# Two ends of a pipelined attention and expert kernel: first and last turns in a new order, the bias on VectorE, two copies on GpSimd

## The chip, the cores and the metric

The kernel runs on one core of a Trainium2 chip. The metric is the device time of one execution in microseconds (us). The kernel before was timed three times: 1186.36, 1189.77 and 1192.18 us, median 1189.77.

## What is computed

4096 tokens of 256 numbers pass a cross attention over a context of 64 numbers per token (16 heads, causal, sequences of 64) and then a layer of 2048 tiny experts:

```python
x = x + tanh(g_xattn) * cross_attention(layernorm(x), ctx)
h = silu(layernorm(x) @ W_up.T + b_up) @ W_down.T + b_down        # 256 -> 1024 -> 128
q = h @ W_q.T                                                      # 2 halves x 8 heads x 64
sim = einsum(q, keys); scores, idx = top_k(sim, 8)                 # of 45 keys, for each half and head
sc, pk = top_k(all 64 sums of the two halves, 8); expert = 45 * ix + iy
z = silu(h . down_embed[expert] * softmax(sc))                     # 64 slots for each token
x = x + tanh(g_ffn) * sum(z * up_embed[expert])
```

## The kernel before

The tokens are cut into 32 tiles of 128. The work is a pipeline of 36 turns. In turn i five stages work on five tiles: L loads tile i and normalises it, A is the attention of tile i-1, Fw is the dense part of the expert layer for tile i-2 (hidden layer, similarities, products z with all 2048 experts, search of the best keys), B decodes the found expert numbers of tile i-3, and Ct (below: the gather and scatter of tile i-4) takes the products of the chosen experts out of z and adds up the rows of up_embed. So turns 2 and 3 have a tile in Fw but none in Ct, turn 4 is the first with all five, turn 33 the first without A, turn 34 has B and Ct alone, turn 35 only Ct. Each engine has its own program, in which every turn is written out in one order by hand; engines wait for each other by semaphores that count tiles (`T.wait` waits for the tile's own event, `T.free` for that of the tile before). An instruction that waits holds up everything behind it on its engine.

The chosen experts are found by one-hot matrices. r_h holds the low 7 bits of the expert numbers; SyncE writes them to `expert_rows` in memory and reads them back to all 128 partitions (`hot_rT`, two transfers of 1 MB); VectorE compares them with the number of the partition (`hot_T`, L675); SyncE transposes the result into `hot_r`. The gather (L977, `gather`) multiplies the one-hot columns of `hot_rT` with z in three bf16 parts: z's upper half, `zl` and `zll`, both made by GpSimd (L388, L367; `rest` is zll). VectorE takes the column by `hot_c` (L791), sums (`picked`, `zs`, `zp`), ScalarE takes a hyperbolic tangent (`zt`), VectorE splits the result u in three bf16 parts and forms `uc` (`coef_parts`, L683); the scatter (L998) brings them to `coef`, and the output product (L1235) multiplies with up_embed. `residual` (L748) adds the result to x1k, which SyncE stores.

In a turn with Ct, ScalarE reads the hidden layer from PSUM with a silu and its bias at once. In turns 2 and 3 it takes another way: `up_bias` (L452) writes hidden + bias to a buffer, `up_tanh` (L459) takes tanh of half of it, and VectorE multiplies (`up_silu`, L696).

The decoding of tile T on VectorE (`decode`): the 8 + 8 index searches (`key_numbers`, L734) give `topi`; ScalarE copies these to `top_rep` with each one repeated 8 times (`repeat_top`); VectorE shifts and casts the positions (`ab_i`, `ab_h`), forms the difference to the best (`dif`, from which ScalarE takes the exponentials `ex` of the softmax, `expert_exp`), compares positions (`eq`, L765), multiplies with `top_rep` (L769) and sums up to r_h (L785). `gates_of_slots` (L711 to L720) makes the softmax and `sm_in`; TensorE transposes it (`slots_T`), ScalarE copies it (`slots_sm`).

## Time and profile before

| | us |
|---|---|
| median of three runs | 1189.77 |
| lowest, highest | 1186.36, 1192.18 |
| the profiled execution, its time | 1183.55 |
| its span, first to last instruction | 1181.8 |

| engine | busy us | share of the span |
|---|---|---|
| TensorE matmul (PE) | 1126.3 | 95% |
| TensorE weight load (PEld) | 1010.2 | 85% |
| VectorE (DVE) | 995.5 | 84% |
| ScalarE (ACT) | 758.6 | 64% |
| GpSimd (POOL) | 331.9 | 28% |

The mean granted clock of TensorE over the span is 0.984 of full speed. The matmuls of one engine overlap a little and their ends are modelled. In rows of a timeline the first number is the start in us from the begin of the span, the second the time from there to the end of the last instruction of the group; in brackets stands the idle time of that engine before it and what ended it.

### The profile page before, as it was taken

What the parts mean: (1) busy time and instruction counts of PE and PEld (TensorE: products, weight loads), DVE (VectorE), ACT (ScalarE), POOL (GpSimd) and SP (SyncE); (2) the same over time, 40 slices, a digit from 0 to 9 for tenths busy, and PEclk for the clock granted to TensorE, in tenths of its full rate; (3) what the DMA queues carried; (4) which work ended last, traced back from release to release, by engine and by line L of the source; (5) the groups of instructions that cost most, each with busy time, mean ns of one, the idle gap of its engine ahead of it and who ended that gap; (6) DMA issues with size and microseconds to landing.
All of it is one profiled execution on the core that took longest, in us unless ns stands there. A gap on an engine that the chain in (4) does not pass through costs nothing. (4 is left out here: it accounts for less than half of the span.)

```text
span 1181.8 us, 47571 instructions
## 1 busy us (share of the span) xinstructions
PE 1126.3 (95%) x18940; PEld 1010.2 (85%) x18940; DVE 995.5 (84%) x4238; ACT 758.6 (64%) x2602; POOL 331.9 (28%) x149
## 2 busy tenths in 40 slices
PE   6886999999999999999999999999999999999768
PEld 4666888999989899898889899898989988898767
DVE  3378888989888898888888898888989888898894
ACT  5676766667776666777666677766667776666311
POOL 4041333232233323223332322333232233322300
PEclk9998999999999999999999999999999999999879
DMA  9034655654565565456466545755654565564372
GB/s 220 20 93 132 156 114 128 155 128 127 133 156 125 117 156 129 124 134 156 103 139 155 122 119 147 155 108 135 150 128 123 142 156 94 148 149 115 109 175 56
DMA packets 304947, 154.51 MB, mean 131 GB/s; under 512 B 282735, under 2 KB 295895, under 8 KB 296535
## 3 DMA queue, kind: packets, MB, share of 16 engines
q1 hardware_dynamic: 304727, 151.47, 53.4%
q8 instruction: 151, 2.47, 0.9%
q14 instruction: 69, 0.57, 0.1%
HBM read 79.62 MB, written 4.72 MB: 71 GB/s over the span
## 5 line engine op out<-in xcount | busy, mean ns | idle before, releaser
L1235 PE MATMUL bank<-ue,coef 128*128 128x256 f32 x1024 | 233.5, 382 | 1.4 <-ACT coef L434 1.4
L1235 PEld LDWEIGHTS bank<-ue,coef 128*128 128x128 f32 x1024 | 191.4, 192 | 25.5 <-ACT coef L434 1.6
L375 POOL TENSOR_TENSOR rstd<-veps,minus_half 128x1 f32<-128x1 f32 x32 | 67.9, 2123 | 454.7 <-DVE veps L877 454.7
L367 POOL TENSOR_TENSOR zll<-zl 128x2048 bf16<-128x2048 f32 x32 | 115.7, 3616 | 238.2 <-DVE r_h L785 238.1
L977 PEld LDWEIGHTS bank<-z,hot_rT 128*128 128x128 bf16 x1984 | 150.3, 96 | 22.8 <-issue 22.8
L998 PE MATMUL bank<-uc,hot_r 128*128 128x32 bf16 x5952 | 155.9, 177 | 8.0 <-issue 7.5
L998 PEld LDWEIGHTS bank<-uc,hot_r 128*128 128x128 bf16 x5952 | 152.5, 96 | 12.9 <-issue 9.6
L977 PE MATMUL bank<-z,hot_rT 128*128 128x32 bf16 x1984 | 156.3, 177 | 1.6 <-DVE picked L662 1.6
L481 ACT ACTIVATE P<-bank,smax 128x64 f32<-128x64 f32 x512 | 151.8, 347 | 6.6 <-DVE smax L690 3.8
L977 PE MATMUL bank<-zl,hot_rT 128*128 128x32 bf16 x1984 | 155.5, 176 | 0.0
L977 PE MATMUL bank<-zll,hot_rT 128*128 128x32 bf16 x1984 | 155.5, 177 | 0.0
L977 PEld LDWEIGHTS bank<-zl,hot_rT 128*128 128x128 bf16 x1984 | 150.8, 96 | 0.1
L977 PEld LDWEIGHTS bank<-zll,hot_rT 128*128 128x128 bf16 x1984 | 150.6, 96 | 0.0
L434 ACT ACTIVATE coef<-bank 128x512 f32<-128x512 f32 x128 | 76.4, 597 | 95.4 <-PE bank L998 95.4
L683 DVE TENSOR_TENSOR uc<-hot_c,u_h 64x1024 bf16<-64x1024 bf16 x192 | 131.6, 685 | 3.3
L1044 PEld LDWEIGHTS bank<-hT,deT 128*128 128x128 f32 x1024 | 122.0, 192 | 8.0 <-ACT hT L583 0.9
L662 DVE TENSOR_TENSOR picked<-bank,hot_c 64x256 f32<-64x256 f32 x256 | 108.1, 422 | 23.2 <-PE bank L977 11.9
L388 POOL TENSOR_TENSOR zl<-z 128x2048 f32<-128x2048 f32 x32 | 116.1, 3629 | 39.3 <-DVE xn L907 20.4
L1044 PE MATMUL bank<-hT,deT 128*128 128x128 f32 x1024 | 125.2, 275 | 0.5 <-ACT hT L583 0.5
L1011 PE MATMUL bank<-xn2T,WupT 128*128 128x128 f32 x1024 | 124.9, 275 | 0.0
L1011 PEld LDWEIGHTS bank<-xn2T,WupT 128*128 128x128 f32 x1024 | 121.6, 192 | 2.5 <-issue 0.8
L481 ACT ACTIVATION_READ_ACCUMULATOR P<-bank,smax 128x1 f32 x512 | 123.5, 241 | 0.0
(161 smaller groups left out, 2209.4 us busy)
## 6 DMA issues: line engine op xcount, KB each, us to landing
hot_rT<-expert_rows SPq DMA_DIRECT2D x62, 1024.0 KB, 6.3
xt<-in_x SPq DMA_DIRECT2D x32, 128.0 KB, 2.4
out<-x1k SPq DMA_DIRECT2D x32, 128.0 KB, 2.1
ct<-in_ctx SPq DMA_DIRECT2D x32, 64.0 KB, 2.3
ue<-in_L_ffn_up_embed SPq DMA_DIRECT2D x1, 2048.0 KB, 13.9
z<-in_L_ffn_W_up SPq DMA_DIRECT2D x1, 1024.0 KB, 7.5
expert_rows<-r_h SPq DMA_DIRECT2D x64, 8.0 KB, 1.8
WupT<-expert_rows SPq DMA_DIRECT2D x1, 1024.0 KB, 4.7
```

The costliest lines, as they stand in the source:

```text
L367: nc.gpsimd.tensor_tensor(zll[:, zs, :, :], zl[:, zs, :, :], top_half(zl[:, zs, :, :]), ALU.subtract).then_inc(S["zll_ok"], 1)
L375: nc.gpsimd.tensor_tensor(rstd[:, :], veps[:, :], minus_half[:, :], ALU.pow).then_inc(S["rstd_ok"], 1)
L388: nc.gpsimd.tensor_tensor(zl[:, 1 - side, :, :], z[:, 1 - side, :, :], top_half(z[:, 1 - side, :, :]), ALU.subtract).then_inc(S["zl_ok"], 1)
L434: nc.scalar.activation(dst, src, ACT.Copy, scale=scale).then_inc(S[done], 1)
L481: last = nc.scalar.activation(P[:, h, :], bS[half][:, SEQ * n:SEQ * n + SEQ], ACT.Exp, bias=smax[:, h:h + 1], accum_out=rsum[:, h:h + 1])
L662: last = nc.vector.tensor_tensor(picked[rows, k % 2, :, :], (late_gather_banks if Ct.late else gather_banks)[k][rows, :].rearrange("s (q h ...
L683: last = nc.vector.tensor_tensor(uc[rows, n, :, C * half:C * half + C].rearrange("s q (c b) -> s q c b", b=2), hot_c[rows, :, :].rearrange ...
L977: last = mm(bank[:, 32 * (q - 16 * k):32 * (q - 16 * k) + 32], (last_rT_parts if T.last else hot_rT_parts)[k // 2][:, q % (Q // 2), :], pa ...
L998: last = mm(bank[:, 32 * (q - 16 * k):32 * (q - 16 * k) + 32], (last_r_parts if Ct.last else hot_r_parts)[k // 2][:, q % (Q // 2), :], uc[ ...
L1011: last = mm(bank[:, 128 * m:128 * m + 128], WupT[:, k, 128 * c:128 * c + 128], xn2T[:, k, :], start=(k == 0), stop=(k == 1))
L1044: last = mm(bS[n % 2][:, 128 * m:128 * m + 128], deT[:, R * c:R * c + R], hT[:, :], start=True, stop=True)
L1235: last = mm(bG0[:, 0:DM], coef[:, c, :, :].rearrange("r h q -> r (h q)"), ue[:, c, :], start=(c == 0), stop=(c == C - 1))
```

## The change

It changes the order of the turns at both ends and moves two kinds of work to other engines. The turns 5 to 32 keep their order.

- Turns 2 and 3 get a program of their own on VectorE, ScalarE and TensorE (`early`). `up_bias` is one VectorE addition per half instead of four ScalarE instructions. The exponentials of both halves come one after the other; the hidden product is made in two halves (`hidden(0)`, `hidden(1)`), the second behind the attention, in the bank bT. The last part of z is copied by ScalarE at the begin of the next turn (`z_part`, tiles 0 and 1). The key weights (KEYS) are copied by VectorE. The decoding of tile 0 is split in `decode_keys` and `decode_picked`.
- `repeat_top` of tiles 0 and 1 is a GpSimd copy (turns 3 and 4). GpSimd makes zl and zll of tile 0 one after the other; zl of tile 1 waits for the second comparison of tile 0.
- Turn 33: TensorE gathers two parts of tile 29, makes the hidden product, gathers the other two, then the similarities; the gather of tile 30 moves from turn 34 to turn 33, ahead of the output product of tile 29. VectorE makes the gates between zp and u, and hot_T and hot_c of tile 30 ahead of the best keys. ScalarE takes the exponentials of tile 30 before the hidden layer. zll of tile 31 waits for r_h of tile 31.
- Turns 34 and 35: the gates of tile 31 likewise; ScalarE keeps x1 behind the coefficients; SyncE stores tile 29 behind the row transfers of tile 31.

```diff
 # SyncE
+                    if B.last:
+                        store(Tile(sp, Ct.t - 1), side)
                     B.free("g_pe3" if B.last else "w_pe3")
...
-                if Ct:
+                if Ct and not (Fw and Fw.last):
+                    store(Ct, 1 - side)
 # GpSimd
+            def repeat_top(T):
+                T.wait("top_i")
+                T.free("pick_ok")
+                nc.gpsimd.tensor_copy(top_rep[:, :, :, :], topi[:, :, :].rearrange("p l a -> p a l").unsqueeze(3).to_broadcast([128, K8, 2 * RH, K8])).then_inc(S["rep_ok"], 1)
...
-                if B and not B.last:
+                if B and B.t == 1:
+                    repeat_top(B)
+                if B and B.t > 0:
                     B.wait("rh_ok")
                     rest(B, side)
                 if L:
...
+                if B and B.t == 0:
+                    repeat_top(B)
...
+                    if B and B.t == 0:
+                        B.wait("hotrT1")
                     nc.gpsimd.tensor_tensor(zl[:, 1 - side, :, :], ...
-                    if Fw.last:
+                    if Fw.t == 0:
                         rest(Fw, 1 - side)
 # ScalarE
+                def early():
+                    masked_keys()
+                    values(0)
+                    values(1)
+                    up_tanh(0)
+                    if B:
+                        keep_x1()
+                    exps(0)
+                    exps(1)
+                    probs_T(0)
+                    probs_T(1)
+                    inverses()
+                    up_tanh(1)
+                    turned_inverses()
+                    hidden()
+                    if B:
+                        expert_exp(B)
+                    similarities(0)
+                    similarities(1)
+                    z_copy(0)
+                    z_copy(1)
+                    if B:
+                        slots_sm()
+                    z_copy(2)
+                    normed()
...
+                if A and Fw and Fw.t in (1, 2):
+                    z_part(Tile(act, Fw.t - 1), side, 3)
...
-                if B and Ct and not B.last:
-                    repeat_top(B)
+                if B and 1 < B.t < TILES - 1:
+                    repeat_top(B)
...
+                if Fw and Fw.last:
+                    expert_exp(B)
 # VectorE
+                def up_bias(n):
+                    if Fw.t == 0:
+                        dve.wait_ge(S["small_in"], 64)
+                    Fw.wait(f"up_pe{n}")
+                    nc.vector.tensor_tensor(up_pre_fill[:, 4 * n:4 * n + 4, :], bG[n][:, :].rearrange("p (a t) -> p a t", a=4),
+                                            bup_sb[:, 4 * n:4 * n + 4].unsqueeze(2).to_broadcast([128, 4, TILE]), ALU.add).then_inc(S[f"pre{n}"], 1)
...
+                def early():
+                    up_bias(0)
+                    if B:
+                        key_numbers(B, side, range(RH))
+                    scores_max(0)
+                    scores_max(1)
+                    statistics()
+                    up_bias(1)
+                    up_silu(0)
+                    if Fw.t == 0:
+                        for n in KEYS:
+                            copy_weights(dve, n)
+                    if B:
+                        key_numbers(B, side, range(RH, 2 * RH))
+                        decode_keys(B)
+                    norm()
+                    row_sums()
+                    if Fw.t == 0:
+                        ...
+                    if B:
+                        decode_picked(B)
+                    up_silu(1)
+                    attended()
+                    if B:
+                        gates_of_slots()
+                    statistics2()
+                    norm2()
+                    best_keys()
+                    if B:
+                        hot_T(0)
+                        hot_T(1)
+                    best_sums(range(RH))
+                    best_numbers()
+                    if B:
+                        key_numbers(Fw, 1 - side, range(RH))
...
+                if B and Ct and not A:
+                    gates_of_slots()
...
+                if Fw and Fw.last:
+                    hot_T(0)
+                    hot_T(1)
+                    columns(B, side)
 # TensorE
+                def early():
+                    queries()
+                    up(0)
+                    values()
+                    scores()
+                    up(1)
+                    if Fw.t == 0:
+                        Fw.wait("pre0")
+                        Fw.wait("pre1")
+                        for n in KEYS:
+                            transpose_weights(n)
+                    probs_T(0)
+                    hidden(0)
+                    if Fw.t == 0:
+                        keys_by_queries()
+                    probs_T(1)
+                    attend()
+                    hidden(1)
+                    output()
+                    if Fw.t == 0:
+                        pe.wait_ge(S["simw_done"], 1)
+                    similarity(0)
+                    similarity(1)
+                    dense(0)
+                    dense(1)
+                    if B:
+                        slots_T()
+                    dense(2)
+                    normed_T()
+                    inputs_T(L, 1 - side)
+                    dense(3)
...
-                    for k in range(1, 4):
+                    for k in range(1, 4 if A else 2):
                         gather(Ct, cs, k)
...
+                if Fw and Fw.last:
+                    gather(Ct, cs, 2)
+                    gather(Ct, cs, 3)
+                    similarity(0)
+                    similarity(1)
...
+                if Fw and Fw.last:
+                    for k in range(4):
+                        gather(B, side, k)
```

## Rows read from the trace of the kernel before

**Rows 1.** Stretches, turns 2, 3, 4, 7, 33, 34: us, busy (instructions), clock, DMA

```profile
29.70:55.40 25.70, 20.88 (x213) 17.57 (x212) 7.30 (x23) 17.95 (x71) 1.22 (x2) 1.00 0.07 19
55.40:80.10 24.70, 19.79 (x175) 16.49 (x173) 18.04 (x108) 19.82 (x76) 8.94 (x4) 0.93 0.25 89
80.10:124.40 44.30, 34.39 (x583) 30.16 (x584) 40.45 (x174) 23.80 (x81) 13.34 (x5) 0.88 0.57 123
159.80:194.20 34.40, 34.40 (x592) 31.05 (x591) 30.01 (x129) 23.64 (x82) 9.75 (x5) 1.00 0.55 132
...
1091.90:1133.90 42.00, 32.77 (x515) 30.05 (x515) 36.49 (x146) 14.65 (x32) 11.41 (x4) 0.84 0.49 120
1133.90:1166.40 32.50, 23.26 (x616) 21.51 (x614) 27.57 (x66) 3.97 (x11) 0.00 (x0) 0.84 0.68 156
```

**Rows 2.** Timeline of ScalarE in turn 2

```profile
34.69 1.20 ACT L452 ACTIVATE coef<-bank,bup_sb 128x128 f32<-128x128 f32 x4
...
37.98 0.31 ACT L481 ACTIVATE P<-bank,smax 128x64 f32<-128x64 f32 x1 [0.65 <-DVE smax L690]
...
40.31 1.18 ACT L452 ACTIVATE coef<-bank,bup_sb 128x128 f32<-128x128 f32 x4
```

**Rows 3.** Timeline of VectorE and TensorE in turn 3

```profile
60.10 0.07 DVE L734 MATCH_VALUE_LOAD topi<-top,sims 128x8 f32 x1
...
62.89 0.67 DVE L696 SCALAR_TENSOR_TENSOR up_act<-up_act,coef 128x512 f32<-128x512 f32 x1
...
68.42 0.20 DVE L785 CAST r_h<-rc_i 128x64 bf16<-128x64 uint32 x1
...
71.74 2.05 PE L1044 MATMUL bank<-hT,deT 128*128 128x128 f32 x16
```

**Rows 4.** Timeline of ScalarE, TensorE and VectorE in turn 4

```profile
93.91 1.06 ACT L434 ACTIVATE top_rep<-topi 128x1024 bf16<-128x1024 uint32 x1 [10.11 <-DVE topi L734]
...
97.40 0.64 PE L1027 MATMUL bank<-causal,ident_h 64*64 64x512 bf16 x2 [9.55 <-issue]
...
100.78 1.29 DVE L690 TENSOR_REDUCE smax<-bank 128x8 f32<-128x512 f32 x2 [2.29 <-PE bank L1032]
```

**Rows 5.** The tile hot_rT over the whole run: duration ns min/median/max

```profile
L675 DVE TENSOR_SCALAR hot_rT<-hot_rT,p_iota x62: 1274/1278/4620, 82.0 to 1125.3; 128x4096 bf16<-128x4096 bf16 x62
```

**Rows 6.** Timeline of GpSimd, begin of the run and turn 3

```profile
9.31 0.29 POOL L421 CAST ident_h<-ident 128x128 bf16<-128x128 f32 x1
...
15.05 1.02 POOL L424 IOTA a_iota<- 128x1024 bf16 x1
...
57.48 3.60 POOL L388 TENSOR_TENSOR zl<-z 128x2048 f32<-128x2048 f32 x1 [3.02 <-DVE sums L705]
```

**Rows 7.** DMA issues by line: count, KB each, median us to landing

```profile
hot_rT<-expert_rows SPq DMA_DIRECT2D x62, 1024.0 KB, 6.3
```

**Rows 8.** Timeline of VectorE and TensorE in turns 33 and 34

```profile
1108.58 0.22 DVE L835 SCALAR_TENSOR_TENSOR u<-zt,zp 128x64 f32<-128x64 f32 x1 [2.61 <-ACT zt L589]
...
1116.89 3.57 DVE L716 CAST sm_in<-rc_i 128x128 f32<-128x128 uint32 x1
1120.38 3.75 DVE L720 TENSOR_TENSOR sm_in<-ex,exr 128x64 f32<-128x64 f32 x2
...
1137.08 1.75 DVE L662 TENSOR_TENSOR picked<-bank,hot_c 64x256 f32<-64x256 f32 x4
...
1148.17 4.21 DVE L683 TENSOR_TENSOR uc<-hot_c,u_h 64x1024 bf16<-64x1024 bf16 x6
...
1124.28 0.66 PE L1058 MATMUL bank<-ident,sm_in 128*128 128x128 f32 x2 [4.86 <-DVE sm_in L720]
1124.73 9.21 PE L1235 MATMUL bank<-ue,coef 128*128 128x256 f32 x32
...
1145.31 0.66 PE L1058 MATMUL bank<-ident,sm_in 128*128 128x128 f32 x2 [6.56 <-DVE sm_in L720]
...
1159.26 7.17 PE L1235 MATMUL bank<-ue,coef 128*128 128x256 f32 x32 [0.69 <-ACT coef L434]
```

More of the change, by code:

```diff
@@ L592, in turn @@
                     probs_T(1)
[L593 to L598 removed]
+                    inverses()
                 if Fw:
@@ L616, in turn @@
                         keep_x1()
-                if B and B.last:
+                if B and not A:
                     slots_sm()
@@ L632, in turn @@
                 if A:
[L633 to L635 removed]
+                    normed()
             start(act, turn, 0)
@@ new lines, in turn @@
+                if Fw and not Ct:
+                    early()
+                    return
+                if A and not Fw:
+                    inputs_T(A, side)
+                if Fw and Ct:
+                    up(0)
+                if A:
+                    queries()
+                if Fw and Ct:
+                    up(1)
+                if A:
+                    values()
+                if Ct and not Ct.late:
+                    gather(Ct, cs, 0)
+                if A:
+                    scores()
@@ new lines, in turn @@
+                if A and not Fw:
+                    transpose_weights(WO)
+                    for n in WUP[:2]:
+                        transpose_weights(n)
+                if Ct and not Ct.late:
+                    for k in range(1, 4 if A else 2):
+                        gather(Ct, cs, k)
+                if A and not (Fw and Ct):
+                    probs_T(0)
+                if A and not Fw:
+                    for n in WUP[2:]:
+                        transpose_weights(n)
+                if Fw:
+                    hidden(0)
+                    hidden(1)
```

344 lines of the change are left out of this document (153 added, 191 removed).

## The prediction

> **What bounds the kernel now.** I read the turns first, as stretches of the whole run [rows 1], then the timeline of each engine inside the turns that the change touches, and last what the engines waited for there. In a full turn TensorE is busy for 34.40 of 34.40 us: 28 of the 36 turns run at that rate, and nothing in them is edited apart from where the helpers stand in the text. The turns at both ends are not full. Turns 2 and 3 keep TensorE busy for 20.88 of 25.70 and 19.79 of 24.70 us, turn 4 for 34.39 of 44.30, turn 33 for 32.77 of 42.00 and turn 34 for 23.26 of 32.50. Whatever the change is worth is in these five turns, and each microsecond saved there comes off the end one for one, since the full turns between them are TensorE's.
>
> In turn 2 the wait that ends last is ScalarE's. It adds the bias itself (1.20 and 1.18 us), and the second of these stands between the two halves of the exponentials; the first half begins at 37.98, after waiting for the row maxima [rows 2]. In turn 4 ScalarE's repeat of the tops waits 10.11 us for VectorE's indices; the masked keys stand behind it, so TensorE's scores come 9.55 us late, and VectorE then waits 2.29 us for them [rows 4]. VectorE had lost time before that: one of its comparisons over hot_rT took 4.62 us where the median is 1.28 [rows 5], which is the one that fell beside GpSimd's zl (3.60 where nothing is in its way [rows 6]). In turn 33 TensorE waits 4.86 us for the gates of the slots, because two of VectorE's small instructions took 3.57 and 3.75 us while GpSimd ran zl and zll back to back; the output product behind the wait took 9.21 us where the next one takes 7.17, at a mean granted clock of 0.84 in that turn, so partly at the lower level of 1.2 GHz. Turn 34 has one more wait of 6.56 us [rows 1, 8].
>
> **Turn 2.** ScalarE loses both bias groups. VectorE gets two additions of 128x512 from PSUM with one small operand; no row has that form, so I bound it by the multiply-add of 128x512 (0.67 us [rows 3]) from below nothing (VectorE stands idle ahead of it) to 0.69 plus a tenth, and take 0.67. Both fall into VectorE's idle time. The maxima no longer stand behind the first up_silu: the scores end at 36.3, half a maximum (0.65) follows, and the first half can begin at 37.0 instead of 37.98: -1.0. The second half no longer has the bias (1.18) and the hyperbolic tangent (about 0.6) ahead of it: -1.8. VectorE's two copies of the keys, ScalarE's before, and the products of keys with queries go under the exponentials. The tail behind the second half keeps its length, as the tangent, the second half of the hidden product, the output projection and the normalisation follow each other as before. Sum for turn 2: -2.8 us.
>
> **Turn 3.** The same edits free ScalarE, but now tile 0's decoding stands in VectorE's queue ahead of the second up_silu, and the hidden product waits for that. From the start of the turn to the end of the scores I keep the 6.5 us of the timeline. Then VectorE: maxima 1.29 [rows 4], statistics 0.8, bias 0.67, up_silu 0.67, the second eight index searches. Sixteen of these go from 60.10 to 62.89, so eight are 1.4 us [rows 3]. That is 4.8. The searches release GpSimd's copy. GpSimd has no copy of that shape: iota of the same output (128x1024 bf16) took 1.02, and the cast of 128x128 took 0.29, eight times which is 2.3 [rows 6]. I take 1.6, between them. By [rows 5, 8] a cast or an operation on two tiles in SBUF waits until GpSimd has finished, so I let VectorE's cast, difference and comparison follow the copy instead of running under it. All decoding is 3.8 us: from 62.89 to the end of r_h at 68.62, less the multiply-add and the maxima [rows 3, 4]; 0.2 of it are two shifts ahead of the copy, 1.0 the held cast, difference and comparison, 2.6 the rest up to r_h. Normalisation and reciprocal stand in between (0.5), up_silu follows (0.7): 1.6 + 3.8 + 0.5 + 0.7 = 6.6. From there half the hidden product 1.1, output 1.0, similarities 1.4, two dense products 2.05 [rows 3], and on ScalarE a copy of z 0.6, the slots 0.9 and a copy of z 0.6 before xn2T, less 0.4 that overlap: 7.2. 6.5 + 4.8 + 6.6 + 7.2 = 25.1 against 24.7 [rows 1]: +0.4 us. The zl and zll of tile 0, now one after the other (2 x 3.60 [rows 6]), begin with ScalarE's late copy of z and end as the statistics end; in front of them stand searches and maxima, which waited for GpSimd nowhere in the trace. zl of tile 1 waits for the last comparison, so these are 2.5 us and not 5.9.
>
> The rule that speaks against the edit is in the Trainium skill, SBUF — State Buffer, section "Who interferes with whom": a VectorE instruction with two SBUF inputs, or in a two-port mode, and a GpSimd instruction that reads SBUF exclude each other for a whole instruction. By it the two copies hold up the decoding, as I count; without it the sum would be 2.4 us better. The trace agrees: 4.62 against 1.28 us [rows 5].
>
> **Turn 4.** From the start of the turn to the maxima it is 100.78 - 80.1 = 20.7 us now [rows 1, 4]. VectorE's queue then becomes the path. Its best keys begin about 2.0 us before the turn instead of 0.6 (-1.4); the comparisons lose the wait for GpSimd (4.62 - 1.28 = -3.3 [rows 5]); the 2.29 us of waiting for scores is gone [rows 4], as ScalarE goes straight on to the masked keys and the scores are done some 6 us before VectorE comes to them; decoding up to the picking costs 0.2 + 1.6 + 1.0 behind GpSimd's copy instead of 1.2 (+1.6). Sum -5.4. TensorE stands idle for some 4.5 us instead of 9.55 and starts again at the lower clock level, as it does at 97.40 now; with the third gather waiting for VectorE I add back 0.4. So -5.0 for turn 4, and -2.8 + 0.4 - 5.0 = -7.4 us for the beginning. The broadcast of tile 0's row numbers is issued some 2.4 us after r_h and takes 6.3 to land [rows 7]; r_h comes 8 to 9 us before VectorE is through with best keys, so it is covered, but by less than 1 us; what it is late goes on this path.
>
> **Turns 33 and 34.** The exponential of tile 30 moves ahead of the hidden product, and the gates go between zp and u. The 2.61 us in front of u [rows 8] become 0.75 of gates and some slack: -1.6 for the coefficients. The gates run before zl of tile 31, which waits for best keys, so the 3.57 and 3.75 go back to tenths, 0.6 together by an estimate from the 0.67 for 128x512 [rows 3]: -6.7 on VectorE. r_h of tile 31 comes 8 us earlier. On TensorE tile 30's gather fills what was idle, and the output product of tile 29 follows without a gap, 7.17 instead of 9.21. It ends at 1129.6 instead of 1133.9. VectorE's residual waits for this product and stands ahead of tile 30's gathered parts, which therefore begin at 1130.1 instead of 1137.08 [rows 8]: -7.0, the smaller of the two gains. From there 5.7 to zp, 0.75 gates, 1.3 for u, 2.5 comparisons (2 x 1.28 [rows 5]), 4.2 coefficients: 1144.5. The coefficients end at 1152.4 now (1148.17 and 4.21 [rows 8]). With tile 31's gather ending just before, the scatter begins 8.0 us earlier. What follows (scatter, output, scatter, output) is unchanged. The store of tile 29 behind tile 31's rows on the DMA queue costs nothing, since nobody waits for it until its buffer is written again. Sum for the end: -8.0.
>
> **The sum.** -7.4 - 8.0 = -15.4 us. The profiled execution took 1183.55 us (span 1181.8 and 1.75 around it), so 1168.2 by it. It is 6.2 us under the median of the runs, 1189.77; the difference is taken from the median: **1174.5 us**, -1.3%. Half a per cent (5.9 us) is about what can be told from no change here.
>
> **Rivals.** A, the copies do not hold up VectorE: 2 x 1.2 us more gain, 1172.0. For it: VectorE's first two shifts may keep ahead of GpSimd; against it: [rows 5, 8].
> B, the copies are dear: every microsecond above 1.6 is paid in turn 3 and in turn 4. At 3.6, the time of zl with twice the elements and two inputs, the gain is 4 us smaller: 1178.5. The Trainium skill, GPSIMD Engine Reference, section "Performance pitfalls for Q7 kernels", has 2.9 cycles for each element where a read steps over more than 8 bytes; the lists lie 32 bytes apart, and an estimate from it is 1024 x 2.9 / 1.2 GHz = 2.5 us, which gives 1176.3. No run so far shows it.
> C, the end gives only what TensorE's own row says, 1133.9 to 1129.6, because VectorE or a lower clock after the new idle stretch (1129.6 to 1139) takes back the rest: -4.3 instead of -8.0, 1178.2. For it: this wait is longer than the 6.56 us of now [rows 8].
> D, nothing measurable: VectorE's queue, now with bias, keys and decoding, takes back all of turns 3 and 4, and C holds too: -2.8 - 2.0 = 1185 or above. Against it: VectorE is busy 7.30 of 25.70 and 18.04 of 24.70 us there [rows 1].
> E, slower: GpSimd's broadcast copy runs element by element. Two copies eat the 15.4 us from 1.6 + 7.7 = 9.3 us each, 9 ns for an element; at 12 us each it is 1195. Against it: 1 us for as many outputs [rows 6].
>
> **How the numbers follow.** My forecast 0.58, A 0.10, B 0.12, C 0.10, D 0.06, E 0.04. Everything but D and E is faster by over 0.5%: 0.90, 0.06, 0.04. The terms alone move by about 2 us at the beginning (the copy from 1.0 to 2.3 is -1.2 to +1.4) and 2 us at the end, the median itself by 3 (1186.36 to 1192.18). With A, B and C inside, the range is 1166 to 1184.
>
> **What would show it.** Right: full turns stay at 34.4; turn 2 near 22.9 us, turn 3 near 25, turn 4 near 39; ScalarE has no long wait in turn 4; GpSimd's top_rep near 1.6 us with a cast of VectorE as long beside it; hot_rT comparisons all near 1.28; no sm_in over 0.4; output product of tile 29 near 7.2; from it a TensorE wait of 9 to 10 us in turn 34. Wrong: a top_rep of 4 us or more, VectorE waiting for the broadcast in turn 3, gates that wait for the exponential, or TensorE held at the lower level through the last scatter.

## The result, and the profile after

The changed kernel takes 1172.45 us (median of 4 runs, 1168.46 to 1175.43) against 1188.07 us before (median of 4, 1185.00 to 1192.18). The ratio is 0.9862, with a 95% interval of 0.9832 to 0.9892. The forecast was 1174.5 us, in a range of 1166 to 1184. The total was right. The sum behind it was not right term by term.

The profiled execution of the changed kernel took 1174.19 us, with a span of 1172.5. Its stretches, to set beside [rows 1] (turns 2, 3, 4, 33, 34; us, busy time and instructions of TensorE, its weight loads, VectorE, ScalarE, GpSimd, then clock, DMA share, GB/s):

```profile
28.90:51.90 23.00, 19.78 (x208) 16.95 (x207) 10.87 (x38) 15.07 (x61) 1.10 (x2) 1.00 0.17 50
51.90:77.90 26.00, 20.56 (x175) 17.03 (x174) 20.86 (x110) 16.85 (x69) 9.30 (x5) 0.87 0.22 83
77.90:116.10 38.20, 34.61 (x589) 31.63 (x589) 35.39 (x161) 23.26 (x83) 13.39 (x6) 0.91 0.66 144
1087.80:1125.70 37.90, 34.40 (x702) 32.08 (x701) 32.10 (x154) 14.72 (x32) 10.32 (x4) 0.95 0.66 145
1125.70:1157.10 31.40, 20.52 (x426) 18.31 (x427) 24.94 (x57) 3.86 (x11) 1.08 (x1) 0.73 0.62 141
```

Cut by ScalarE's copy of xn2T, which opens each turn, the difference of the two profiled executions (9.4 us) is made up as follows.

| stretch | before | after | difference | forecast |
|---|---|---|---|---|
| up to turn 2 | 29.71 | 28.93 | -0.8 | 0 |
| turn 2 | 25.73 | 22.96 | -2.8 | -2.8 |
| turn 3 | 24.69 | 25.96 | +1.3 | +0.4 |
| turn 4 | 44.33 | 38.23 | -6.1 | -5.0 |
| 28 full turns, 5 to 32 | 967.5 | 971.7 | +4.3 | 0 |
| turn 33 to the end | 89.9 | 84.7 | -5.2 | -8.0 |

The first row and the fifth turned out to differ from execution to execution: over all 14 profiled kernels the start of turn 2 lies between 28.9 and 30.8, and the same full turns take 964.1 to 974.1 (leaving out the one kernel that edits them). One profile cannot be read more finely than that.

**Turn 2.** ScalarE's exponentials begin 7.36 us after the start of the turn (36.29 - 28.93), where it was 8.27 [rows 2], and no bias interrupts them.

```profile
34.97 0.63 ACT L465 ACTIVATE up_act<-coef 128x512 f32<-128x512 f32 x1
36.29 0.31 ACT L487 ACTIVATE P<-bank,smax 128x64 f32<-128x64 f32 x1 [0.68 <-DVE smax L735]
```

**Turn 3.** GpSimd's copy, VectorE's cast beside it, and TensorE behind the second multiply-add. The answers to [rows 3, 6]:

```profile
63.14 1.04 POOL L372 CAST top_rep<-topi 128x1024 bf16<-128x1024 uint32 x1 [1.84 <-DVE topi L786]
```

```profile
63.30 0.95 DVE L814 CAST ab_h<-ab_i 128x128 bf16<-128x128 uint32 x1
...
67.76 0.20 DVE L843 CAST r_h<-rc_i 128x64 bf16<-128x64 uint32 x1
67.87 0.69 DVE L748 SCALAR_TENSOR_TENSOR up_act<-up_act,coef 128x512 f32<-128x512 f32 x1
```

```profile
68.61 2.07 PE L1237 MATMUL bank<-up_act,WdT 128*128 128x128 f32 x8 [2.15 <-DVE up_act L748]
70.47 1.91 PE L1201 MATMUL bank<-WoT,oT 128*128 128x256 f32 x4
72.18 2.07 PE L1157 MATMUL bank<-simW,hT 128*128 128x360 f32 x4
```

The copy took 1.04 us, not the 1.6 of the sum. The cast is held up until the copy ends (0.95; it takes 0.23 where GpSimd makes no copy, as shown below). TensorE waited 2.15 us, the granted clock fell to 0.50 in that wait, and what followed ran at the lower level: the half of the hidden product takes 2.07 us against 1.06 in turn 2.

**Turn 4.** Comparisons and scores no longer wait [rows 4, 5]. TensorE's wait shrinks from 9.55 to 2.91 us, now in front of a gather:

```profile
L720 DVE TENSOR_SCALAR hot_rT<-hot_rT,p_iota x4: 1278/1280/1280, 77.2 to 110.0; 128x4096 bf16<-128x4096 bf16 x4
```

```profile
91.20 1.29 DVE L735 TENSOR_REDUCE smax<-bank 128x8 f32<-128x512 f32 x2
```

```profile
91.31 0.18 PE L1082 MATMUL bank<-z,hot_rT 128*128 128x32 bf16 x1 [2.91 <-DVE picked L707]
```

**The end.** VectorE in turn 33: the gates take tenths of a microsecond, and u follows without a wait. TensorE from tile 29's output product on. Set them beside [rows 8]:

```profile
1102.33 0.36 DVE L772 TENSOR_TENSOR sm_in<-ex,exr 128x64 f32<-128x64 f32 x2
1102.61 0.21 DVE L977 SCALAR_TENSOR_TENSOR u<-zt,zp 128x64 f32<-128x64 f32 x1
```

```profile
1118.55 7.15 PE L1380 MATMUL bank<-ue,coef 128*128 128x256 f32 x32
1132.70 0.66 PE L1163 MATMUL bank<-ident,sm_in 128*128 128x128 f32 x2 [7.01 <-DVE sm_in L772]
...
1140.54 2.65 PE L1103 MATMUL bank<-uc,hot_r 128*128 128x32 bf16 x100 [0.24 <-issue]
1144.45 2.57 PE L1103 MATMUL bank<-uc,hot_r 128*128 128x32 bf16 x92 [1.26 <-issue]
1147.71 9.37 PE L1380 MATMUL bank<-ue,coef 128*128 128x256 f32 x32 [0.69 <-ACT coef L449]
...
1162.56 7.17 PE L1380 MATMUL bank<-ue,coef 128*128 128x256 f32 x32 [0.69 <-ACT coef L449]
```

Tile 30's scatter begins 52.7 us after the start of turn 33; before it was 60.7, so up to there the 8.0 us of the forecast are there. Then they are partly lost. TensorE pauses 1.26 us in the middle of the scatter, after 100 of its 192 products. The program waits only ahead of each group of 48 products (ahead of the 1st, 49th, 97th and 145th), so none of its waits stands there. The output product behind the scatter takes 9.37 us instead of 7.17. (`<-issue` in a row means only that the profile shows nothing that ended the idle time.) The stretches around the pause (scatter, pause, rest of the scatter, start and rest of the output product), with the granted clock behind the busy times:

```profile
1140.50:1143.10 2.60, 2.56 (x100) 2.58 (x100) 2.42 (x6) 0.60 (x1) 0.00 (x0) 1.00 1.60 186
1143.10:1144.40 1.30, 0.09 (x4) 0.00 (x0) 1.16 (x3) 0.60 (x1) 0.00 (x0) 1.00 0.53 114
1144.50:1147.00 2.50, 2.50 (x92) 2.41 (x92) 2.17 (x6) 0.60 (x1) 0.00 (x0) 0.67 1.27 290
1147.70:1152.00 4.30, 4.29 (x10) 3.49 (x11) 3.67 (x9) 0.40 (x2) 0.00 (x0) 0.50 0.00 0
1152.40:1157.00 4.60, 4.60 (x26) 3.96 (x25) 1.19 (x2) 0.00 (x0) 0.00 (x0) 1.00 0.01 4
```

The clock is at 1.00 (2.4 GHz) up to the pause, falls behind it, and is at 0.50 (1.2 GHz) for the first 4.3 us of the output product.

### The profile page after: what moved, and what is told of

Read it like the earlier page. It is cut to its first block, busy times and chain, and to the rows that moved or that the text cites. A ratio compares the mean times of both kernels' runs of the same rounds, so it can differ in the third digit from the quotient of the medians.

```text
span 1172.5 us, 47591 instructions
## 1 busy us (share of the span) xinstructions
PE 1125.2 (96%) x18940; PEld 1010.7 (86%) x18940; DVE 989.9 (84%) x4244; ACT 753.0 (64%) x2582; POOL 332.5 (28%) x151
## 4 chain that ended last, share of the span: by engine, by line
PE 89%; DVE 3%; issue 1%; ACT 0%; DVEq 0%
PE bank L1380 19%; PE bank L1103 14%; PE bank L1082 13%; PE bank L1116 9%; PE bank L1149 9%; PE bank L1237 5%; PE bank L1157 3%; PE bank L1216 3%; PE bank L1201 3%; PE bank L1175 2%; PE bank L1137 2%; PE bank L1132 2%; PE bank L1226 2%; PE bank L1251 1%; PE bank L1213 1%
## 5 line engine op out<-in xcount | busy, mean ns | idle before, releaser
L403 POOL TENSOR_TENSOR zl<-z 128x2048 f32<-128x2048 f32 x32 | 115.3, 3602 | 44.3 <-DVE xn L889 20.7
```

The source lines that it names most:

```text
L403: nc.gpsimd.tensor_tensor(zl[:, 1 - side, :, :], z[:, 1 - side, :, :], top_half(z[:, 1 - side, :, :]), ALU.subtract).then_inc(S["zl_ok"], 1)
```

## Experiments

Twelve more kernels ran. Ratios are to the kernel before, timed beside it; stretches are from each kernel's profile, in us; "output" is the second last output product, and "pause" is TensorE's in the scatter ahead of it, with the number of products before it.

| kernel | ratio, 95% interval | turn 2 | turn 3 | turn 4 | full turns | turn 33 to end | pause | output |
|---|---|---|---|---|---|---|---|---|
| before | 1 | 25.7 | 24.7 | 44.3 | 967.5 | 89.9 | 0.68 at 115 | 7.17 |
| changed | 0.9862 (0.9832 to 0.9892) | 23.0 | 26.0 | 38.2 | 971.7 | 84.7 | 1.26 at 100 | 9.37 |
| start only | 0.9926 (0.9906 to 0.9945) | 23.0 | 25.9 | 38.2 | 968.6 | 91.8 | 1.05 at 100 | 8.70 |
| end only | 0.9912 (0.9890 to 0.9933) | 25.9 | 24.4 | 44.4 | 966.6 | 81.5 | 0.61 at 115 | 7.17 |
| tile 1's top on ScalarE | 0.9861 (0.9839 to 0.9882) | 23.0 | 25.2 | 39.2 | 972.5 | 85.3 | 1.26 at 100 | 9.79 |
| both tops on ScalarE | 0.9870 (0.9843 to 0.9896) | 24.3 | 25.9 | 38.6 | 964.1 | 85.0 | 1.26 at 100 | 9.70 |
| copy four times | 0.9903 (0.9874 to 0.9933) | 23.9 | 29.0 | 41.6 | 967.2 | 83.6 | 1.26 at 100 | 8.65 |
| bias on ScalarE | 0.9908 (0.9894 to 0.9922) | 30.0 | 24.8 | 39.7 | 974.1 | 85.1 | 1.26 at 100 | 10.13 |
| idle time filled | 0.9854 (0.9837 to 0.9871) | 23.0 | 23.5 | 40.7 | 968.0 | 85.1 | 1.63 at 66 | 9.64 |
| residual later | 0.9820 (0.9796 to 0.9845) | 23.7 | 25.9 | 38.2 | 967.8 | 80.9 | none | 7.17 |
| filled, residual later | 0.9828 (0.9813 to 0.9843) | 23.0 | 23.6 | 40.5 | 969.1 | 82.6 | none | 7.17 |
| 113 products ahead | 0.9860 (0.9821 to 0.9899) | 23.0 | 26.2 | 38.4 | 965.9 | 84.4 | 0.96 at 115 | 8.84 |
| 64 products ahead | 0.9872 (0.9836 to 0.9908) | 24.3 | 26.2 | 38.4 | 971.0 | 88.4 | 0.90 at 36, 1.57 at 163 | 9.97 |
| dense product in the scatter | 1.0016 (0.9995 to 1.0037) | 23.0 | 25.9 | 39.2 | 989.3 | 80.6 | none | 7.17 |

The stretches of single profiles differ without any edit in them, and turn 2 shows it with the clock beside it. It took 23.7 to 24.3 us in four kernels that leave its order as changed; there the mean granted clock in it was 0.93, and 1.00 where it took 22.96. Turns 3 and 4 together take 64.1 to 64.6 us in the changed kernel and in those that edit nothing in these two turns (start only, residual later, both shifts).

### The two ends by themselves

Each engine's turn function of one kernel is used for turns 33 to 35 and that of the other for all earlier turns:

```
end = Ct and (not Fw or Fw.last)
(turn_late if end else turn_early)(L, A, Fw, B, Ct, side)
```

> The changed kernel with turns 33 to 35 in the order of the kernel before. Theory (the two ends are independent): turn 5 begins near 116.1 us as in the changed kernel (124.5 before), the stretch from the start of turn 33 to the end of the span is 89.9 as before, and the gain over the kernel before is 124.46 - 116.08 = 8.4 us, ratio 0.993. Rival (the 4.3 us by which the 28 full turns were longer in the profile of the changed kernel, 971.7 against 967.5, come from the new start): the full turns are near 971.7 here too, the gain is about 4 us, ratio 0.9965.

> The kernel before with turns 33 to 35 in the new order. Theory (independent ends): turn 5 begins at 124.5 as before, the stretch from the start of turn 33 to the end of the span is 84.7 as in the changed kernel, gain 5.2 us, ratio 0.9956. By the recorded prediction it would be 8.0 us, ratio 0.9933. Rival (the second last output product is slow in that one execution only): it takes 7.2 here and the stretch is 82.5, gain 7.4.

Turns 2 to 4 are those of the changed kernel or of the kernel before, to within 0.3 us, and the full turns did not grow with either, so the two ends can be taken by themselves. The ends are not the same to that degree: 91.8 us where 89.9 was expected, with a pause of 1.05 instead of 0.68 us and an output product of 8.70 instead of 7.17, and 81.5 where 84.7 was expected. The gains are 8.8 us (0.0074 of 1190) and 10.5 us (0.0088, with an interval that excludes the 0.9956 expected); together they are more than the 16.4 that the ratio of the changed kernel gives, but within the intervals. In the profiles the end alone gave 8.4 us, since the output product took 7.17 us there. The rival for that run had this product right (and 7.4 us for the stretch): 9.37 is no fixed part of the new order. But the slow product is not a matter of one execution either, as all kernels with the new order at both ends have 8.65 to 10.13, but for those in which the pause goes.

### The repeats of the tops on ScalarE

Tile 1's first, and then both (tile 0's behind the exponentials of turn 3):

```
-                if B and B.t == 1:            # GpSimd
-                    repeat_top(B)
-                if B and 1 < B.t < TILES - 1:  # ScalarE
+                if B and 0 < B.t < TILES - 1:
```

> The changed kernel, but tile 1's repeat of the tops is ScalarE's again, ahead of the masked keys in turn 4, as before the change. Theory 1 (in turn 4 VectorE's own queue sets the time, and ScalarE's wait in front of the masked keys was covered by it): the indices are there at 85.8, the repeat ends near 86.9, masked keys 89.1, scores 90.7, still ahead of VectorE's maxima at 91.2; VectorE's cast is 0.23 instead of 0.95; turn 4 is 38.2 within 1 us. Theory 2 (the recorded one, ScalarE's wait in front of the masked keys carries the stall): TensorE's scores come 4 to 5 us later, the maxima wait for them, turn 4 is 3 to 5 us longer, 41 to 43.

> The changed kernel with both early repeats of the tops on ScalarE (tile 0's behind the exponentials in turn 3, tile 1's ahead of the masked keys in turn 4), so GpSimd makes none. Theory (VectorE's queue is the path through turns 3 and 4, and GpSimd's copy costs it the 0.72 us by which its cast is held up, 0.95 against 0.23): the copy runs from 64.0 to 65.1 in turn 3, VectorE's cast takes 0.23, r_h of tile 0 comes up to 0.7 us earlier after the start of turn 3 (15.2 instead of 15.9), turn 4 costs the 1.0 us more that tile 1's copy on ScalarE cost by itself; turns 3 and 4 together 63.7 to 64.7 against 64.2, ratio 0.986 as the changed kernel. Rival (ScalarE has no room in turn 3, and moving the copies to GpSimd is a large part of the gain): the second tangent and multiply-add come over 1 us later, turns 3 and 4 together 66 or more, ratio 0.988 or above.

With tile 1's copy back on ScalarE the wait in front of the masked keys is back, and the maxima wait for scores:

```profile
86.97 1.06 ACT L447 ACTIVATE top_rep<-topi 128x1024 bf16<-128x1024 uint32 x1 [4.41 <-DVE topi L784]
```

```profile
93.84 1.29 DVE L733 TENSOR_REDUCE smax<-bank 128x8 f32<-128x512 f32 x2 [2.30 <-PE bank L1135]
```

Yet the turn grows by 1.0 us only, as theory 1 said, though by another way than it said: the scores do come after VectorE's picking, by 2.30 us. The hidden product then takes 2.03 us at the full level where it took 3.33, which gives 1.3 us back. Turn 3 was 0.7 us shorter in this profile (mean granted clock 0.93 instead of 0.87), with r_h of tile 0 at the same place, 16.07 us after the start of the turn. Turns 3 and 4 together are 64.4 us against 64.2, within the 64.1 to 64.6 of kernels that change nothing there. With both copies on ScalarE, VectorE's cast takes 0.23, and r_h of tile 0 ends 0.3 us earlier after the start of turn 3. Turns 3 and 4 together take 64.5 us, against 64.2 in the changed kernel. The copies on GpSimd gain nothing that can be measured; what the start gains comes from the rest of the new order and the bias.

### The copy four times over

```
+                for n in range(3):
+                    nc.gpsimd.tensor_copy(top_rep..., topi...).then_inc(S["again"], 1)
+                    pool.wait_ge(S["again"], 3 * T.t + n + 1)
```

> The changed kernel with GpSimd's copy of the tops done four times over in both turns, three of them for nothing: 3 x 1.04 = 3.1 us later each time. Theory 1 (the copy stands on the path in both turns): turn 3 grows from 26.0 to about 29, turn 4 from 38.2 to about 41, 6 us in all, ratio to the kernel before near 0.991. Rival (the copy is covered by the normalisation, the maxima and the searches that VectorE does meanwhile): under 2 us in all, ratio 0.986 to 0.988. The cast of VectorE's beside it stays near 0.95 if only one instruction at a time holds it up, and grows to 3 or 4 us if the port is held for the whole row of copies.

The copies run for 4.70 us instead of 1.04. Turn 3 grows by 3.1 us and turn 4 by 3.4: each microsecond more costs 0.8 us in turn 3 and 0.9 in turn 4 (3.1 and 3.4 by 3.66). A longer copy is on the path in both. The size of the copy was an error of the forecast, its place was not. VectorE gets its turn between two copies: the cast stays at 0.95, and the comparison after it takes 1.52 instead of 0.68.

### The bias on ScalarE

```
+                    up_bias(0)
                     up_tanh(0)
...
                     exps(0)
+                    up_bias(1)
                     exps(1)
```

> The changed kernel with the bias of the first two tiles added by ScalarE again, the first half ahead of the first tangent and the second between the two halves of the exponentials. Theory (ScalarE sets turn 2, VectorE sets turn 3): turn 2 grows from 22.96 by 0.5 (1.2 less the 0.68 that ScalarE waits for the maxima) and 1.2, to 24.7; in turn 3 VectorE has two additions of 0.69 less ahead of the second multiply-add, and the turn stays at 25.9 or falls by up to 1.4. Rival (ScalarE sets both): both turns grow by 1.7.

Turn 3 behaved (24.8, 1.1 less). Turn 2 did not: it takes 7.0 us more and not 1.7. The exponentials end 13.6 us after the start of the turn instead of 12.2, 1.4 later, which is near the 1.7. But in the new order TensorE's transposition of the keys waits for the second bias (it ends at 41.49), and what follows runs at the lower level, which holds from 41.5 to 55.2. (L1060 is this transposition, L1068 the products of keys with queries; zl and z are the profile's names for the buffers that they share.)

```profile
41.59 1.05 PE L1060 MATMUL bank<-ident,zl 45*128 45x45 f32 x8 [2.79 <-issue]
...
45.33 3.65 PE L1068 MATMUL bank<-z,zl 64*128 64x45 f32 x32
```

```profile
45.30:49.00 3.70, 3.70 (x34) 3.59 (x34) 0.00 (x0) 0.00 (x0) 0.00 (x0) 0.50 0.00 0
```

The products of keys with queries took 1.99 us in the changed kernel, and 3.65 at a clock of 0.50. The bias on VectorE is therefore worth more inside the new order than the 2.8 us by which turn 2 fell against the old one; the ratio of the whole kernel is 0.9908 without it and 0.9862 with it, 5.5 us.

### Idle time filled

```
+                    if B:                      # turn 3, ahead of hidden(1)
+                        for _ in range(6):
+                            mm(bP0[:, :], ident_h[:, :], causal[...], start=True, stop=True)
+                if B and B.last:               # turn 34, ahead of slots_T()
+                    for _ in range(28):
+                        mm(bD[:, :], ident_h[:, :], causal[...], start=True, stop=True)
```

> The changed kernel with idle TensorE time filled by products whose results nobody reads: 6 of 128x128 by 512 columns in turn 3, where TensorE waits for VectorE's second multiply-add, and 28 in turn 34, where it waits for tile 31's slots. Theory (the lower clock level comes from TensorE having stood idle): turn 3's second half of the hidden product takes 1.06 instead of 2.07, the output projection 1.03 instead of 1.91, the similarities 1.38 instead of 2.07, and turn 3 is near 23.5 to 24.5 instead of 25.9; the second last output product takes 7.17 instead of 8.65 to 9.78, and the stretch from the start of turn 33 to the end is 81.5 to 82.5 instead of 83.6 to 85.3. Rival (the level there has nothing to do with the idle time just before, as the 7.17 of the end-only kernel after the same 7.0 us of idling would say): both unchanged within the spread, and the products cost what they overrun the wait.

In turn 3 the theory held: TensorE's wait shrinks to 0.85 us, and the products behind it take 1.16, 1.03 and 1.37 us. Turn 3 falls by 2.4 us. Turn 4 grows by 2.4, and the kernel is as fast as without. TensorE and VectorE of this kernel:

```profile
68.33 1.24 PE L1277 MATMUL bank<-causal,ident_h 128*128 128x512 bf16 x5
70.43 1.16 PE L1237 MATMUL bank<-up_act,WdT 128*128 128x128 f32 x8 [0.85 <-DVE up_act L748]
```

```profile
77.72 1.28 DVE L720 TENSOR_SCALAR hot_rT<-hot_rT,p_iota 128x4096 bf16<-128x4096 bf16 x1
80.17 1.29 DVE L720 TENSOR_SCALAR hot_rT<-hot_rT,p_iota 128x4096 bf16<-128x4096 bf16 x1 [1.17 <-DMA hot_rT<-expert_rows]
```

The second comparison now waits 1.17 us for tile 0's broadcast rows. It starts 10.4 us after r_h ends (69.77), and 10.5 after it in the changed kernel (78.44 - 67.96), where VectorE did not have to wait. From the start of r_h to the start of the maxima of turn 4 it is 23.4 us in both kernels. So the path from turn 3 into turn 4 goes through r_h, the rows' transfer and VectorE, and TensorE's lower level in turn 3 cost nothing.

In turn 34 the rival held: 27 recorded products at a granted clock of 1.00 fill 5.99 of the 7 us, and the output product still takes 9.64. The filling, then the scatter up to the pause, the pause, the rest of the scatter and the start of the output product:

```profile
1123.80:1129.70 5.90, 5.90 (x27) 2.52 (x26) 5.42 (x14) 0.00 (x0) 1.11 (x1) 1.00 0.69 228
...
1138.60:1140.30 1.70, 1.70 (x66) 1.67 (x67) 1.56 (x4) 0.37 (x1) 0.00 (x0) 1.00 1.77 158
1140.40:1141.90 1.50, 0.00 (x0) 0.00 (x0) 1.32 (x4) 0.13 (x1) 0.00 (x0) 1.00 0.48 103
1142.00:1145.40 3.40, 3.37 (x126) 3.27 (x125) 2.64 (x7) 1.19 (x2) 0.00 (x0) 0.78 0.98 224
1146.10:1150.00 3.90, 3.67 (x8) 2.77 (x9) 3.32 (x9) 0.36 (x2) 0.00 (x0) 0.50 0.02 4
```

The long idle time is not what slows the output product; the end-only kernel says the same from the other side, with 7.17 behind an unfilled wait of 7.0 us. What the slow ones share is the pause inside the scatter. With 6 + 28 = 34 products ahead of it that pause moved from the 100th product to the 66th.

### Where the pause falls

The trace lists loads of instructions by DMA, 16 KB each. One fell into 1141.6 to 1143.2 of the changed kernel, ahead of the pause that ended at 1144.45:

```profile
q8 instruction: 1, 0.02, 5.7%
```

That load landed at 1143.14, as TensorE came to the end of the 100th product (1143.19). All pauses of over 0.2 us in the full turns lie in scatters too. In the changed kernel, the kernel before and the kernel with ScalarE's bias there are 24 of them, in all kernels but the last of the table 104, and each ended 1.2 to 1.6 us after such a load had landed. The changed kernel has 132 of these loads in its 28 full turns, for 16491 recorded products, one in 125. The Trainium skill, Runtime: NRT & Kernel Launch, section "Instruction fetch mechanics", says that an engine's instructions come in 16 KiB blocks of 256 and that crossing a block is mostly hidden. With one weight load and one product at a time that is, by an estimate from it, a block in 128 products. The block agrees with the trace (16 KB, one in 125 products), and mostly hidden it is too: 9 of the 132 loads were followed by a pause of over 0.2 us. The nine all fall into the row of short products. To test it I put small products ahead:

```
+                if B and B.last:
+                    for _ in range(113):       # and 64
+                        mm(bD[:, 0:32], ident_h[:, :], causal[:, 0, 0:32], start=True, stop=True)
```

> The changed kernel with 113 small products (128x128 by 32 columns, results read by nobody) on TensorE in turn 34, in the 7.0 us in which it waits for tile 31's slots. Theory (the second last output product is slow because TensorE pauses inside the scatter of tile 30 until a load of instructions has landed; where the pause falls depends on how many instructions lie ahead): pauses so far came after 100 of the 192 products (1.05 to 1.26 us, output 8.65 to 10.13), after 66 with 28 products ahead (1.63 us, output 9.64), and after 115 (0.61 and 0.68, output 7.17). Loads are 16 KB each and come once in 128 products, so 113 ahead put it 15 later, at 115: pause 0.6 to 0.7, output 7.17, stretch from the start of turn 33 to the end 81.5 to 82. Rival 1 (the 7.0 us of idling sets the level): it is filled here by about 3 us only, output 8.6 to 10. Rival 2 (chance of the execution): either.

> As the kernel with 113 small products, but 64. Theory (instruction loads): the pause moves ahead by 64, to about 36 of the scatter's 192 products and a second one may come near 164; it stays above 1 us, the second last output product takes 8.6 to 10. Rival 1 (idling sets the level): output as with 113. Rival 2 (chance): either.

The scatter and output product of tile 30, first with 113 and then with 64 products ahead:

```profile
1135.73 3.22 PE L1103 MATMUL bank<-uc,hot_r 128*128 128x32 bf16 x115 [0.26 <-issue]
1139.91 2.09 PE L1103 MATMUL bank<-uc,hot_r 128*128 128x32 bf16 x77 [0.96 <-issue]
1142.68 8.84 PE L1383 MATMUL bank<-ue,coef 128*128 128x256 f32 x32 [0.69 <-ACT coef L449]
```

```profile
1143.87 1.07 PE L1103 MATMUL bank<-uc,hot_r 128*128 128x32 bf16 x36 [1.57 <-issue]
1145.84 3.54 PE L1103 MATMUL bank<-uc,hot_r 128*128 128x32 bf16 x127 [0.90 <-issue]
1150.95 0.94 PE L1103 MATMUL bank<-uc,hot_r 128*128 128x32 bf16 x29 [1.56 <-issue]
1152.57 9.97 PE L1383 MATMUL bank<-ue,coef 128*128 128x256 f32 x32 [0.69 <-ACT coef L449]
```

The places came out to the product: after 115, and after 36 and 163 (164 was expected). The length did not: 0.96 us and not 0.6 to 0.7, so this shift did not free the output product, and 8.84 lies in the range of its first rival, which the filled wait had already refuted. A pause ends 1.2 to 1.6 us after the load has landed, so it is the longer the later the load lands. In the changed kernel it landed 0.05 us before TensorE reached the place (pause 1.26), with 113 products ahead 0.58 us before (0.96), in the end-only kernel 0.67 us before (0.61). What makes a load land then and not earlier stays open.

That long pauses bring the lower level is argued from how the profiles agree, and not isolated: no run changed the pause and left all else alone. In the scatter of tile 30 all 14 agree (output products of 8.65 us and more behind pauses of 0.90 to 1.63 us, 7.17 behind 0.61, 0.68 or none). In the full turns a long pause does it often but not always: of the ten longest of the 104 (0.97 to 1.32 us) seven were followed by a stretch at a granted clock of 0.50 and three were not; of the other 94 none was.

### The residual of tile 29 later

```
-                if Ct and not (B and B.last):
+                if Ct and not (B and B.last) and not (Fw and Fw.last):
                     residual(Ct, cs)
...
+                if B and B.last:               # behind gates_of_slots()
+                    residual(Tile(dve, Ct.t - 1), side)
```

> The changed kernel, but VectorE adds tile 29's residual in turn 34 behind tile 30's gathered parts instead of ahead of them. Theory (VectorE's wait for the output product of tile 29, idle 2.63 us, lies on the path of the end): the gathered parts begin 35.1 us after the start of turn 33 instead of 38.3, the coefficients and the scatter of tile 30 2.8 us earlier (near 49.9 instead of 52.6), and the stretch to the end is 2.8 us shorter. Rival (the rows of tile 31 or TensorE's own gathers set the scatter): scatter at 52.6 within 0.5, end unchanged.

> Both of the last edits but one together: filled idle time in turns 3 and 34, and the residual of tile 29 later. Theory: turn 3 near 24, the scatter of tile 30 near 49.9 after the start of turn 33, second last output product 7.17, the end stretch near 79; in all 4 to 6 us under the changed kernel, ratio to the kernel before 0.981 to 0.983. Rival (neither wait is on the path): 0.986.

The gathered parts begin 35.3 us after the start of turn 33, as expected, but the scatter comes at 52.5 and not at 49.9. VectorE runs into tile 31's rows instead (L720 is its comparison; for the last tile the rows lie in buffers that held weights, hence the names), and in TensorE the scatter goes through without a pause. The last line is the window of the scatter, with the granted clock behind the busy times:

```profile
1128.63 1.29 DVE L720 TENSOR_SCALAR WupT<-WupT,p_iota 128x4096 bf16<-128x4096 bf16 x1 [0.60 <-DMA WupT<-expert_rows]
1131.41 1.29 DVE L720 TENSOR_SCALAR deT<-deT,p_iota 128x4096 bf16<-128x4096 bf16 x1 [1.50 <-DMA deT<-expert_rows]
```

```profile
1137.04 5.14 PE L1105 MATMUL bank<-uc,hot_r 128*128 128x32 bf16 x192 [1.54 <-issue]
1142.87 7.17 PE L1382 MATMUL bank<-ue,coef 128*128 128x256 f32 x32 [0.69 <-ACT coef L449]
```

```profile
1137.10:1142.10 5.00, 5.00 (x192) 4.97 (x192) 4.50 (x11) 1.79 (x3) 0.00 (x0) 0.71 1.30 201
```

The rival for the mechanism was right, and yet the end is shorter (80.9, 3.8 us less): TensorE's wait (1.54 us) now lies ahead of the scatter. The load that came too late before lands at 1137.59, 2.1 us before TensorE has done 100 products, so there is no pause. The lower level is not gone: it falls into the scatter (0.71 on average), whose short products hardly notice it, and is over when the output product begins (1.00 from 1142.9 on). This has the lowest ratio of all, 0.9820; its interval still touches that of the changed kernel, so the gain over it is likely and not shown. Filling the idle time on top of it gave nothing: 0.9828 lies in the range that was expected, but the scatter came at 54.2 and not at 49.9, and the end took 82.6 us and not 79.

### A longer product inside the scatter of the full turns

```
                     scatter(0)
                     scatter(1)
+                    if A and Fw:
+                        dense(3)
                     scatter(2)
```

> The kernel with tile 29's residual later, and in the full turns the fourth dense product (8 to 16 longer products, 1 us) moved into the middle of the scatter, with ScalarE's copy of it behind the second copy of coefficients. Theory (TensorE's pauses in the full turns, all inside the scatter, are waits for instruction loads; longer products in between give the load its time): the pauses of 0.3 to 1.3 us in a quarter of the full turns go, the 28 full turns take 961 to 964 us instead of 967 to 974, and the ratio to the kernel before is 0.975 to 0.979 (0.982 without the move). Rival (the scatter stalls wherever the loads come, or ScalarE's later copy holds the next turn up): full turns 967 or more, ratio 0.982 or above.

The pauses are gone: each of the 28 full turns takes 35.30 to 35.64 us. But all of them are 1 us longer, 989.3 in all and not 961 to 964, and the ratio is 1.0016. That is where the rival put it, though for neither of its reasons. The fourth dense product had covered TensorE's wait for the coefficients (here VectorE ends them at 423.26), which is now open 28 times:

```profile
423.47 2.55 PE L1108 MATMUL bank<-uc,hot_r 128*128 128x32 bf16 x96 [0.86 <-issue]
```

```profile
PE bank L1108 <- issue: 23.9, 28, 0.9
```

That costs 23.9 us, where the pauses cost 5.4 us in 9 waits in the changed kernel.

## Why the prediction was right, and where it was wrong

- **Turn 2: right.** -2.77 us against -2.8. The first half of the exponentials begins 0.9 us earlier (1.0 forecast) and the second ends 2.6 us earlier; the tail behind it is the same to 0.2. The same 22.96 came in six of the kernels with the new start.
- **Turn 3: the copy was over-priced and the clock was left out.** The copy took 1.04 us, not 1.6. The step "half the hidden product 1.1, output 1.0, similarities 1.4" took 2.07, 1.91 and 2.07, because TensorE had waited and fell to the lower level; that is 2.6 us more. The second half of the hidden product began 16.7 us after the start of the turn, where the sum has 17.9. The forecast of +0.4 became +1.3.
- **Turn 4: the right cause, under-sized.** -6.1 against -5.0. From the start of the turn to the maxima it is 13.4 us instead of 20.7, -7.3 where the sum has -5.4: the best keys begin 3.1 us before the turn and not 2.0, and the copy costs VectorE's cast 0.7 and not 1.6; the comparisons (-3.3) and the wait for scores (-2.3) are as forecast. Behind the maxima 1.2 us are lost and not 0.4, as the hidden product takes 3.33 instead of 2.03 at the lower level. The rows give these parts; the runs isolated only one. With ScalarE's wait put back VectorE waits 2.30 us again, but turn 4 grows by 1.0 only, and turns 3 and 4 together by 0.2.
- **Turns 3 and 4 belong together.** -4.8 us against -4.6. The cover of tile 0's rows, "by less than 1 us", was in fact as good as none (0.1 us): filling TensorE's idle time took 2.4 us off turn 3 and put them on turn 4.
- **The end: the step "What follows (scatter, output, scatter, output) is unchanged" failed.** The scatter of tile 30 begins 8.0 us earlier, as forecast. In the profiled execution 2.2 us of that went to the output product at the lower level and 0.6 to the longer pause ahead of it (1.26 against 0.68). Over the kernels whose end is the changed one, unshifted and unfilled, the stretch is 81.5 to 85.3, against 89.9 and 91.8 with the old end: with the old start the new end gained 8.4 us, with the new start 7.1. So the -8.0 holds only where the pause stays short. TensorE's wait in turn 34 was 7.0 us and not 9 to 10. The lower level, which the prediction named as a sign of being wrong for the last scatter, came in the second last one and in its output product.
- **Rival A** had the right sign, but for the size of the copy and not for the port: the cast was held up. **Rival B** had the size wrong, as has its estimate of 2.5 us from the Trainium skill, GPSIMD Engine Reference, section "Performance pitfalls for Q7 kernels": the trace has 1.04 us for these 1024 elements. Its rule that a longer copy is paid in both turns held (0.8 and 0.9 us for each). **Rival C** came near the end of that one profile (-4.3 against -5.2), and not near those of the two kernels with one end each (-8.4 and -7.1), and its cause was wrong: with the idle stretch filled the output product stayed slow. **D and E** did not come.
- **The sum.** -15.4 forecast, -15.6 between the medians. That it is as close as 0.2 us is luck: the errors of turns 3, 4 and of the end cancelled in part, the interval is some 3.6 us either way, and the two profiles differ by 9.4 us only, as their full turns differ by 4.3 the other way. The profile of the kernel before was also 4.5 us under its median; where its other executions lose that, no profile here shows.

## What to carry over

Price a turn together with the one that inherits its results: what turn 3 lost at the lower clock level and what it won back by filling were both swallowed by the same transfer in turn 4. When an engine's work is moved earlier, look at what stands behind it for the cover it gave, a wait for coefficients or a load of instructions, and let a wait that cannot be avoided fall in front of a row of short products and not into it. And compare one profile with several of the same code before a difference of a few microseconds is put down to a change.

## What the runs showed of the hardware

- A stream of short products (128x32, one in some 26 ns) runs into waits for its own instructions: 16 KB loads, one in 125 products, a pause behind some of them (9 of 132 in the changed kernel's full turns), 0.2 to 1.6 us long, each ended 1.2 to 1.6 us after the load had landed. In the three profiles followed, full turns take 34.33 us without a pause and 36.3 to 37.6 with one of 0.97 to 1.30 us; this is a good part of what makes the same full turns 964 to 974 us long.
- The short products take hardly longer at the lower level (192 of 128x32: 5.36 us for a gather with the residual later, at a granted clock of 0.50; 4.95 us for a scatter in a full turn, at 1.00); the output product with its 256 columns does (0.43 us for a product at 0.50, 0.22 at 1.00).
- GpSimd and VectorE wait for each other one instruction at a time: with four copies in a row VectorE's cast was held up to the end of the first one only (it ends at 66.56, the first copy at 66.48, the fourth at 70.14), and the comparison behind it then took 1.52 us instead of 0.68.
